# Causal masks as contraction rows, and query tiles of 32 queries by four heads, in a two-sweep attention kernel

**Trace summary.** The page is one execution under the profiler, slowest core; times in us unless marked ns, Lnnn a source line. Parts: engine busy times, 40 slices in busy tenths (PEclk is TensorE's granted clock), DMA queues, the critical chain, the costliest instruction groups (busy, mean ns, idle before and its releaser), DMA issues.

```text
span 594.3 us, 12838 instructions
## 1 busy us (share of the span) xinstructions
PE 569.4 (96%) x5065; PEld 320.6 (54%) x5065; DVE 458.8 (77%) x1073; ACT 384.4 (65%) x834; POOL 90.3 (15%) x200
## 2 busy tenths in 40 slices
PE   7678999999999999999999999999999999999997
PEld 6555564545554555545465555555554645454347
DVE  2457799887889899888889999888888988885102
ACT  2323427566777686776777776867676775767961
POOL 5402131100011311210202123100002020100101
PEclk8878799999999999999999999999999999999999
DMA  6011110010000010011000110111010100000000
GB/s 186 6 63 66 81 50 2 20 51 9 35 15 29 29 60 3 24 51 37 22 21 25 40 44 3 39 50 41 4 40 4 40 3 19 3 2 2 18 2 19
DMA packets 16975, 18.65 MB, mean 31 GB/s; under 512 B 2427, under 2 KB 14555, under 8 KB 16915
## 3 DMA queue, kind: packets, MB, share of 16 engines
q1 hardware_dynamic: 16243, 17.47, 8.9%
q10 hardware_dynamic: 672, 0.36, 0.2%
HBM read 11.90 MB, written 5.24 MB: 29 GB/s over the span
## 4 chain that ended last, share of the span: by engine, by line
PE 81%; ACT 7%; DVE 4%; DMA 4%; issue 2%; SPq 1%; POOL 1%; POOLq 0%; ACTq 0%
PE o_ps L771 23%; PE st L745 21%; PE s1p L721 20%; PE st L749 5%; PE s1p L724 4%; ACT probs L865 4%; PE misc L652 3%; DVE mx_pair L1018 2%; ACT z L847 2%; PE misc L647 1%; DMA q_sb<-q_parts_dram 1%; DMA wkv<-in_w_kv 1%; PE misc L682 1%; DMA q_parts_dram<-q_parts 1%; PE st L757 1%
## 5 line engine op out<-in xcount | busy, mean ns | idle before, releaser
L865 ACT ACTIVATE probs<-st 128x512 f32<-128x512 f32 (+2 forms) x640 | 311.3, 563 | 137.7 <-PE st L749 83.4
L1018 DVE TENSOR_REDUCE mx_pair<-s1p 128x1 f32<-128x512 f32 (+3 forms) x432 | 260.5, 661 | 43.1 <-PE s1p L721 24.7
L721 PE MATMUL s1p<-k_sb,q_sb 72*128 72x512 bf16 (+3 forms) x768 | 226.5, 331 | 3.5 <-issue 2.6
L745 PE MATMUL st<-q_sb,k_sb 75*128 75x512 bf16 (+3 forms) x768 | 224.0, 330 | 4.3 <-ACT probs L865 2.3
L771 PE MATMUL o_ps<-probs,v_sb 128*32 128x512 f32 (+3 forms) x1536 | 144.8, 495 | 0.0
L1018 DVE TENSOR_REDUCE mx<-s1p 128x2 f32<-128x256 f32 (+2 forms) x192 | 104.9, 593 | 25.9 <-PE s1p L724 25.1
L721 PEld LDWEIGHTS s1p<-k_sb,q_sb 72*128 72x128 bf16 x768 | 74.7, 100 | 80.0 <-DVE mx_pair L1018 24.3
L745 PEld LDWEIGHTS st<-q_sb,k_sb 75*128 75x128 bf16 x768 | 74.3, 98 | 69.9 <-ACT probs L865 27.4
L749 PE MATMUL st<-causal,ident 128*128 128x128 bf16 x512 | 102.3, 222 | 0.0
L724 PE MATMUL s1p<-ident,causal 128*128 128x128 bf16 x512 | 101.5, 222 | 0.0
L771 PEld LDWEIGHTS o_ps<-probs,v_sb 128*32 128x32 f32 x1536 | 40.2, 109 | 65.7 <-issue 57.2
(11 more groups left out here) (107 smaller groups left out, 307.0 us busy)
## 6 DMA issues: line engine op xcount, KB each, us to landing
q_sb<-q_parts_dram SPq DMA_DIRECT2D x31, 288.0 KB
q_parts_dram<-q_parts SPq DMA_DIRECT2D x24, 128.0 KB
x_sb<-in_x SPq DMA_DIRECT2D x8, 256.0 KB, 4.5
out<-out_sb SPq DMA_DIRECT2D x8, 256.0 KB, 2.3
q_sb<-mT SPq DMA_DIRECT2D x14, 24.0 KB
const<-in_consts SPq DMA_DIRECT2D x1, 320.0 KB, 5.0
q_sb<-q_parts SPq DMA_DIRECT2D x5, 32.0 KB
q_sb<-q_parts ACTq DMA_DIRECT2D x4, 32.0 KB
```

The costliest lines, as they stand in the source:

```text
L721: last = mm(ps[:, e * width:(e + 1) * width], queries[:, h0 + e, at:at + P], k_sb[0:ROWS, b, lo:lo + width], start=True, stop=not diagonal)
L745: last = mm(ps[:, e * w:(e + 1) * w], k_sb[0:ROWS_MAX, b, P * ki:P * ki + P], q_sb[0:ROWS_MAX, slot, c, h0 + e, first:BLK], start=True, st ...
L865: nc.scalar.activation(probs[:, s % PROBS, h0:h0 + per, 0:w], st[n % 3][:, 0:per * w].rearrange("p (e w) -> p e w", e=per), ACT.Exp, scale ...
L1018: v.tensor_reduce(dst, s1p[n % 3][:, 0:heads * width].rearrange("p (e w) -> p e w", e=heads), axis=AX.X, op=ALU.max, negate=True).then_inc ...
```

**Old kernel.**

| | before |
|---|---|
| median of the runs | 595.36 us |
| profiled execution: time, span | 596.07 us, 594.3 us |
| TensorE (PE) busy | 569.4 us (96%) |
| VectorE (DVE) busy | 458.8 us (77%) |
| ScalarE (ACT) busy | 384.4 us (65%) |
| GpSimd (POOL) busy | 90.3 us (15%) |
| chain of waits, by engine | PE 81%, ACT 7%, DVE 4%, DMA 4% |
| chain, TensorE's part by line | o_ps L771 23%, st L745 21%, s1p L721 20%, st L749 5%, s1p L724 4% |

**Computes.**

```python
# x: (4, 1024, 128) float32, 16 heads of 8, latent 64
x = x + 0.5 * ffn(layernorm(x), w_real, w_imag, bias)
x = x + attn(layernorm(x), Wc_down, Wq_up, Wkv_up, Wc_proj)
x = x + 0.5 * ffn(layernorm(x), w_real, w_imag, bias)

def ffn(x, w_real, w_imag, bias):
    y_freq = einsum('bnd,do->bno', fft(x, axis=-1), complex(w_real, w_imag))
    return real(ifft(y_freq, axis=-1)) + bias

def attn(x, Wc_down, Wq_up, Wkv_up, Wc_proj):
    latent = x @ Wc_down
    q = (latent @ Wq_up).reshape(B, T, 16, 8)
    k, v = split(latent @ Wkv_up)          # one key and value head of 8 for all 16 heads
    att = einsum('bthd,bsd->bhts', q, k) / sqrt(8)
    att = softmax(where(causal, att, -inf))
    return einsum('bhts,bsd->bthd', att, v).reshape(B, T, 128) @ Wc_proj
```

**Modification.** Sweep 1 works on tiles of 32 queries by four heads (128 partitions). Queries are stored so that query 32 f + j of a block of 512 lies at position 16 j + f. Each of the 32 queries of a tile has a contraction row (1 at that query, 0 elsewhere); opposite to it stand copies of the keys, four for each 128 keys of a block, whose rows hold -1e38 where the key is later than the query. A DMA fills these copies from the transposed keys of each block, with a ring of four. The diagonal tiles of sweep 2 use the same copies as weights, with 107 rows (72, 32 and 3), in four matmuls of 32 queries by four heads; tiles off the diagonal use plain keys whose 32 rows are zero. The maxima go from the partitions to their rows by three DMAs for each half unit, without transpose or copy. Sweep 1 has 640 tiles (624 before) and 768 matmuls of scores (768 before); sweep 2 has 608 tiles (640 before) and 1,152 matmuls of scores (768 before).

```diff
+def copy_tiles(c):
+    out = [(c, c, f, 2, FINE * (f + 2)) for f in range(0, HALF // 2, 2)]
+    return out + [(c, c, f, 1, FINE * (f + 1)) for f in range(HALF // 2, HALF)]
+S1 = copy_tiles(0)
+S1 += [(1, 0, f, 1, BLK) for f in range(HALF)] + copy_tiles(1)
...
+        def key_copies(queue, j):
+            b, c, slot = j // 2, j % 2, j % COPY_SLOTS
+            for i in range(TILES):
+                width = P * (i + 1)
+                queue.dma_start(
+                    kd_sb[0:ROWS, slot, COPY_AT[i]:COPY_AT[i + 1]].rearrange("r (f t) -> r f t", t=width),
+                    k_sb[0:ROWS, b, BLK * c:BLK * c + width].unsqueeze(1).broadcast_to([ROWS, FINES, width])
+                    ).then_inc(kd_loaded[j], 16)
...
 # q, on TensorE
-                    mm(misc_of[at][:, :], w_dq[:, :], z2T[m][:, :], start=True, stop=True
+                    mm(misc_of[at][:, :].rearrange("p (j f) -> p j f", f=HALF), w_dq[:, :],
+                       z2T[m][:, :].rearrange("p (f j) -> p j f", j=FINE), start=True, stop=True
...
+            def fine_queries(rows, slot, c, fine):
+                return q_sb[0:rows, slot, c, :, :].rearrange("r h (j f) -> r f (h j)", f=HALF)[:, fine, :]
 # sweep1
-                for e in range(heads):
-                    last = mm(ps[:, e * width:(e + 1) * width], queries[:, h0 + e, at:at + P],
-                              k_sb[0:ROWS, b, lo:lo + width], start=True, stop=not diagonal)
-                    if diagonal:
-                        last = mm(ps[:, (e + 1) * width - P:(e + 1) * width], causal16[:, :],
-                                  ident16[:, :], start=False, stop=True)
+                for e in range(fines):
+                    if c and not copied:
+                        last = mm(ps[:, :], fine_queries(ROWS, slot, 1, fine), k_sb[0:ROWS, b, 0:BLK],
+                                  start=True, stop=True)
+                    else:
+                        at = copy_columns(fine + e)
+                        last = mm(ps[:, width * e:width * (e + 1)], fine_queries(ROWS_FINE, slot, c, fine + e),
+                                  kd_sb[0:ROWS_FINE, (2 * b + c) % COPY_SLOTS, at:at + width], start=True, stop=True)
 # scores (sweep 2)
-                for e in range(per):
-                    last = mm(ps[:, e * w:(e + 1) * w], k_sb[0:ROWS_MAX, b, P * ki:P * ki + P],
-                              q_sb[0:ROWS_MAX, slot, c, h0 + e, first:BLK],
-                              start=True, stop=ki < 4 * c)
-                    if ki >= 4 * c:
-                        last = mm(ps[:, e * w:e * w + P], ident16[:, :], causal16[:, :],
-                                  start=False, stop=True)
+                if diagonal:
+                    i = ki % TILES
+                    for f in range(FINES):
+                        keys = COPY_AT[i] + f * P * (i + 1) + P * i
+                        last = mm(ps[:, P * f:P * (f + 1)], kd_sb[0:ROWS_MAX, (2 * b + c) % COPY_SLOTS, keys:keys + P],
+                                  fine_queries(ROWS_MAX, slot, c, first // FINE + f), start=True, stop=True)
+                else:
+                    for e in range(per):
+                        last = mm(ps[:, e * w:(e + 1) * w].rearrange("p (j f) -> p j f", j=FINE),
+                                  k_sb[0:ROWS_MAX, b, P * ki:P * ki + P],
+                                  q_sb[0:ROWS_MAX, slot, c, h0 + e, :].rearrange("r (j f) -> r j f", f=HALF)
+                                  [:, :, HALF - w // FINE:], start=True, stop=True)
 # values
-                    last = mm(o_ps[32 * h:32 * h + 32, first:BLK], v_sb[:, b, ki, :],
-                              probs[:, s % PROBS, h, 0:w], start=(ki == 0), stop=(ki == 4 * c + 3))
+                    last = mm(o_ps[32 * h:32 * h + 32, :].rearrange("p (j f) -> p j f", f=HALF)[:, :, first // FINE:],
+                              v_sb[:, b, ki, :], probs[:, s % PROBS, h, 0:w].rearrange("k (j f) -> k j f", j=FINE),
+                              start=(ki == 0), stop=(ki == 4 * c + 3))
 # exponential, on ScalarE: probs before its source in the diagonal tiles
+                    if diagonal:
+                        dst = all_[:, :, :, 0:FINES].rearrange("k h j f -> k f h j")
+                        src = ps[:, :].rearrange("k (f h j) -> k f h j", f=FINES, h=GH)
...
 # max_rows, on the DMA queue of SyncE
-                    sp.dma_start(q_sb[ROWS:ROWS_MAX, slot, :, :, :].rearrange("a c h t -> a (c h t)"), mT[turn][:, :]
+                for c in (0, 1) if part == 2 else (part,):
+                    for a in range(PARTS):
+                        sp.dma_start(q_sb[ROWS_FINE + a:ROWS_FINE + a + 1, slot, c, :, :].rearrange("a h t -> a (h t)"),
+                                     m_parts[turn][:, c, a, :]).then_inc(max_loaded[slot][c], 16)
```

More of the change, by code:

```diff
@@ L19 @@
 ROWS = PARTS * PARTS * HD
-ROWS_MAX = ROWS + PARTS
-ROWS_ALL = 96
+FINE = 32
+FINES = P // FINE
+HALF = BLK // FINE
+ROWS_FINE = ROWS + FINE
+ROWS_MAX = ROWS_FINE + PARTS
 NT = T // P
+COPY_AT = [FINES * P * i * (i + 1) // 2 for i in range(TILES + 1)]
+COPY_SLOTS = 4
 PROBS = 4
 SLOTS = 4
+S1_BANKS, ST_BANKS = 3, 3
 LEAD = 18
@@ L42, in constants, with causal_rows, copy_columns @@
     c[:, C_NSIN:C_NSIN + P] = -np.sin(turn)
-    c[:, C_CAUSAL:C_CAUSAL + P] = np.where(j[:, None] > j[None, :], HIDE, 0.0)
     return c.astype(np.float32)
[L47 to L59, removed]
+def causal_rows():
+    keep, hide = np.float32([1.0, HIDE]).view(np.uint32) >> 16
+    r = np.arange(FINE)
+    queries = np.where(np.arange(BLK)[None, :] // HALF == r[:, None], keep, 0)
+    keys = np.full((FINE + PARTS, BLK), keep)
+    keys[:FINE] = 0
+    copies = np.full((FINE + PARTS, COPY_AT[-1]), keep)
+    for i in range(TILES):
+        late = np.arange(P * (i + 1)) - P * i
+        for f in range(FINES):
+            at = COPY_AT[i] + f * P * (i + 1)
+            copies[:FINE, at:at + P * (i + 1)] = np.where(late[None, :] > FINE * f + r[:, None], hide, 0)
+    return [a.astype(np.uint16) for a in (queries, keys, copies)]
+def copy_columns(fine):
+    i = fine // FINES
+    return COPY_AT[i] + fine % FINES * P * (i + 1)
+def copy_tiles(c):
+    out = [(c, c, f, 2, FINE * (f + 2)) for f in range(0, HALF // 2, 2)]
+    return out + [(c, c, f, 1, FINE * (f + 1)) for f in range(HALF // 2, HALF)]
+S1 = copy_tiles(0)
+N1_HALF = len(S1)
+S1 += [(1, 0, f, 1, BLK) for f in range(HALF)] + copy_tiles(1)
 N1 = len(S1)
-N1_HALF = sum(t[0] < NT // 2 for t in S1)
 def s1_order():
@@ L87, with diagonal_group @@
 CHUNKS, GROUP = s2_groups()
+def diagonal_group(s):
+    return GROUP[s][3] >= TILES * GROUP[s][2]
 def s2_tiles():
@@ L93, in s2_tiles @@
     for s, (_, u, c, ki, w, first) in enumerate(GROUP):
-        per = 1 if w > 256 else 2
-        out += [(s, h, per) for h in range(0, GH, per)]
+        if diagonal_group(s):
+            out.append((s, 0, GH, P, True))
+            w -= P
+        per = min(GH, BLK // w) if w else GH
+        if w:
+            out += [(s, h, per, w, False) for h in range(0, GH, per)]
     return out
@@ L197, in after @@
             if name == "kT":
-                self.k_at[j] = done
+                self.copy_keys(j)
             self.chain(rest, j, finish, done)
@@ L225, in store, with copy_keys @@
         self.at(self.pe + STORE_STEP, lambda: self.load(j))
+    def copy_keys(self, j):
+        last = LAST_ST[GROUPS * (j // 2 - 2) + GROUPS - 1, j % 2] if j >= COPY_SLOTS else 0
+        if self.n_st < last:
+            self.at(self.pe + .5, lambda: self.copy_keys(j))
+        elif last and self.exp_end[last - 1] > self.pe:
+            self.at(self.exp_end[last - 1], lambda: self.copy_keys(j))
+        else:
+            self.items.append(("sp", "copy", j))
+            self.k_at[j] = self.pe + COPY_STEP
     def load(self, j):
@@ L252, in maxima @@
         done = self.on_pool(self.on_dve(self.dve, DVE_STEP["max"]) + .1, POOL_STEP["max"]) + .1
[L254 to L258, removed]
+        self.items.append(("sp", "max", u, part))
+        for c in range(2) if part == 2 else (part,):
+            self.max_at[u, c] = done + MAX_STEP
     def s1_ready(self):
@@ L275, in run_s1 @@
         u, t = S1_ORDER[n]
-        tb, lo, width, h0, heads, diagonal = S1[t]
+        fines, width = S1[t][3:]
+        columns = fines * width
         self.items.append(("s1", n, u, t))
-        self.pe += heads * (width / 2400 + .005 + (.058 if diagonal else 0))
-        self.red_end.append(self.on_dve(self.pe + HAND, .09 + heads * width / 960))
+        self.pe += columns / 2400 + .015 * fines
+        self.red_end.append(self.on_dve(self.pe + HAND, .09 + columns / 960))
         self.n_s1 += 1
@@ L289, in st_ready @@
             return None
-        s, h0, per = ST[n]
+        s = ST[n][0]
         _, u, c, ki, w, first = GROUP[s]
@@ L300, in run_st @@
         n = self.n_st
-        s, h0, per = ST[n]
-        _, u, c, ki, w, first = GROUP[s]
+        s, h0, per, w, diagonal = ST[n]
         self.items.append(("st", n))
```

(135 more changed lines are left out.)

91 lines of the change are left out of this document (45 added, 46 removed).

**Predicted.** TensorE was taken to set the pace until VectorE takes over: 595 us less about 66 gives 529, plus 10 for waits and 5 for the start makes 544. Predicted 545 us, 526 to 578 in 8 of 10 cases.

**Effect.** New time over old: 1.128, so slower.

The changed kernel takes 672.16 us, the median of four runs (669.58 to 675.0), beside 595.88 us for the kernel before: a ratio of 1.128, 95% interval 1.123 to 1.133. It is slower by 76 us.

The account below looks back on a forecast made before the run.

Parts of the forecast that it names:

- masks and columns gone: Both sweeps: 1,024 mask matmuls (about 60 us) and 20,480 sweep 1 columns (about 8.5 us) leave TensorE; it gains about 66 us.
- waits among the engines: TensorE and VectorE, of nearly equal load and joined by three banks each way, wait for each other: 10 us.
- a later start: First key copies, 737 KB, stand between transposed keys and sweep 1's first matmul: about 5 us more.
- the strongest way to the other side: Strided reads hold 512 diagonal matmuls and 768 weight loads 80 ns longer each: over 100 us back, about 640 us; small chance.
- a step of 64 bytes in the diagonal exponentials' writes: Exponentials are written with a step of 64 bytes; named beside the strided reads, with no size given.

**Why the prediction was wrong.**

The forecast was 545 us (526 to 578): masks and columns gone, 66 us off TensorE, 10 us back for waits among the engines, 5 us for a later start. Stepped reads and writes stood in that sum at nothing. The time is 672.2 us.

**The main cause is the stepped moving operand of the diagonal tiles in sweep 2.** The change lays the 32 queries by four heads of a tile 32 bytes apart, and a 128-column matmul that reads them holds TensorE for 0.227 us instead of 0.055. With 128 neighbouring queries read in those 512 matmuls, and nothing else changed but a constant in the exponent's scale, the kernel took 591.4 us: 81 of the 127 us between forecast and result, and more than the 76 us by which the changed kernel is slower than the one before. 512 times 0.17 us is 87 us.

**The step of the forecast that failed** is that it gave stepped reads no term in the sum, and only a small chance beside it. As the strongest way to the other side it named 512 diagonal matmuls and 768 weight loads held 80 ns longer each, and gave it little because no row showed such a read in bf16. The read held a diagonal matmul not 80 but 170 ns longer; a weight load grew from about 100 to 148 ns and was mostly hidden behind the matmul before it: with the weights' step alone removed the kernel took 663.4 us, 9 us less. The way was right in kind, mis-sized, and above all given the chance of an exception when it was sure to happen. No row of a read of 128 bf16 with that step meant that the price was unknown, not that it was small.

**The clock was no term of the sum.** The span times one minus the mean granted clock is an estimate of the time lost to the lower level, at most, as it counts stretches in which TensorE waited: 594.3 x 0.02 = 12 us before, 670.3 x 0.056 = 38 us after, and 589.2 x 0.026 = 15 us with the diagonal reads contiguous. So most of the 26 us more came and went with the stepped matmuls, and the 81 us hold both their length and the clock. The Trainium skill, "TensorE: Matmul & The Clock Gate", in its Part 1, describes a clock that is lowered by default and released by activity. The records here agree in part: the kernel before was at a granted clock of 0.66 from 30 to 40 us, where TensorE was busy for 6.7 of 10 us, and at 1.00 from 100 to 500 us, where it was busy for 398 of 400. But in the changed kernel TensorE was at 2.4 GHz and busy for 6.67 of the 7 us from 298 to 305 us, while three groups of stepped matmuls ran, and fell to 1.2 GHz right after (0.57 from 305 to 309 us). With the same matmuls unstepped the clock averaged 1.00 from 100 to 500 us, with one fall at 217 us. A step alone does not do it: in the kernel before with its masks laid out with steps, where a mask held TensorE for up to 0.21 us, the clock averaged 1.00 from 70 to 590 us. Why stepped matmuls bring it down in the changed kernel no record shows.

**ScalarE was taken as unchanged.** The forecast named a step of 64 bytes in the diagonal exponentials' writes, without a price. By the layout that is the step of a quarter of these tiles; the others have 48, 32 and 16 bytes. In the changed kernel the medians of one are 1.03, 1.08, 1.09 and 1.13 us in this order, and 0.60 to 0.65 us where the step is removed, so all pay. Together, 480 exponentials of 512 columns, 128 of them diagonal, took 310.5 us with the steps and 251.7 us without. In the kernel without stepped reads, removing the steps took the time from 585.4 to 569.4 us. Removed alone from the changed kernel, with the reads still stepped, it was 655.0 us (643.3 to 657.2, with the clock between 0.976 and 0.950).

**The masks and columns were sized roughly right, the waits too small.** With all steps out, TensorE's busy time is 520.5 us instead of 569.4, 49 us less where the forecast took 66 off, and the kernel takes 569.4 us, 0.953 of before. The change's own idea is worth 27 us then, not 50. Where the rest went can be seen from 100 to 500 us, busy us of each engine:

| from 100 to 500 us | PE | DVE | ACT | clock |
|---|---|---|---|---|
| before | 398.3 | 350.4 | 287.5 | 1.00 |
| after | 391.5 | 293.7 | 290.9 | 0.97 |
| diagonal reads contiguous | 385.9 | 338.2 | 331.6 | 1.00 |
| all stepped reads contiguous | 382.8 | 340.8 | 333.6 | 0.99 |
| and exponentials too | 389.5 | 352.0 | 300.5 | 1.00 |

Without steps no engine is quite full: TensorE, busy for 389.5 of 400 us, waits for the banks that VectorE and ScalarE have yet to empty. Waits of the weight loads (PEld) from 100 to 500 us in that kernel: what waited, for whom, us in total, times, longest. Here `s1p` are scores of sweep 1, for which VectorE (DVE) finds the maxima `mx` and `mx_pair`, and `st` scores of sweep 2, for which ScalarE (ACT) writes `probs`.

```profile
PEld s1p L800 <- DVE mx_pair L1099: 22.4, 65, 0.8
PEld st L828 <- ACT probs L960: 21.0, 70, 0.8
...
PEld s1p L796 <- DVE mx_pair L1099: 18.8, 59, 0.9
...
PEld s1p L800 <- DVE mx L1099: 14.1, 33, 0.8
```

These four are 76 us; in the kernel before, the same waits of both sweeps together were 40 us:

```profile
PEld s1p L721 <- DVE mx_pair L1018: 19.3, 48, 0.8
PEld st L745 <- ACT probs L865: 10.3, 34, 0.6
PEld s1p L721 <- DVE mx L1018: 10.2, 16, 0.8
```

Part of such a wait lies under a running matmul, so the difference is not the time lost, but it points to where the 10 us of the forecast were too few. The later start was sized about right: the first matmul of sweep 1 starts at 41.79 us in the changed kernel instead of 34.56, 7 us where the forecast had 5.

```profile
34.56 0.31 PE L721 MATMUL s1p<-k_sb,q_sb 72*128 72x128 bf16 x1
```

```profile
41.79 1.34 PE L796 MATMUL s1p<-kd_sb,q_sb 104*128 104x64 bf16 x8 [2.82 <-DMA q_sb<-q_parts]
```

So the 127 us between forecast and result are 81 for the stepped diagonal reads, 6 for the two other stepped reads removed after them, 16 for the stepped writes removed last, and 24 between 569.4 and 545 us, which were not split further.

**What to carry to other kernels.**

Before a change of layout is priced, write down the step in bytes of every operand that TensorE streams and of every result that ScalarE writes; an access that no row shows is measured first, in a few matmuls put into the kernel at hand. A mask taken away may be worth less than its start-to-start time when the engines beside it have little room: here VectorE was busy for 350 of 400 us before, and even without any step half of the expected gain did not arrive. Summed busy time hid the cause, since TensorE looked 94% busy in a kernel in which it worked at a quarter of its speed on the diagonal tiles of sweep 2.

**What the runs showed of the hardware.**

- In the kernel before with only the masks laid out with a step, a moving operand of 128 bf16 held TensorE for 0.06 us at steps of 2 and 4 bytes, 0.10 us at 8 bytes and 0.21 us at 16 and 32 bytes; in the changed kernel it was 0.227 us at 32 bytes. The Trainium skill, "SBUF — State Buffer", in the section on the DMA port swizzle, gives SBUF lines of 16 bytes and says that a step of up to 8 bf16 is free. Here that step took 0.21 us against 0.06, and 4 bf16 took 0.10 us, so the measurement decides against it; that 32 bytes cost no more than 16 fits lines of that size.
- Weight loads pay less: 148 ns on average at 32 bytes against 103 with neighbouring columns. In the kernel before with stepped masks, which are weights in sweep 1, the medians were 98 ns at 2 and 4 bytes, 113 at 8, and 144 at 16 and 32.
- The q projection's float32 moving operand with a step of 128 bytes took 1,046 ns on average instead of 661 ns without it.
- ScalarE's writes of single float32 pay at every step that this kernel has: exponentials of 512 columns had medians of 1.13 us at 16 bytes, 1.09 at 32, 1.08 at 48 and 1.03 at 64, against 0.60 to 0.65 us without a step. Those in runs of 12 neighbouring float32 paid next to nothing: 508 against 501 ns on average.
- Results in PSUM in runs of 12 float32 cost TensorE nothing that shows: the value matmuls of 384 columns took 486 ns with them (all other steps out), and 490 ns without, in the kernel before.
